# A one-layer language-model tower on one core: softmax weights scaled, then turned; the norm's variance from a Gram matrix

## The chip, the cores and the metric

One core of one Trainium2 chip runs the whole kernel in one launch. The metric is device time in microseconds. Five engines take part: TensorE (PE in the rows; PEld is its weight load), VectorE (DVE), ScalarE (ACT), GpSimd (POOL) and SyncE (SP), which here only issues DMAs.

## The reference

4096 tokens (16 rows of 256) pass an embedding with 75 features projected to 512, an attention layer with 16 heads on 4 KV heads (32 columns a head), and an FFN in which the best 4 of 64 low-rank experts are chosen for each token. All of it is fp32.

```python
h = (emb[x] @ W + b) * sqrt(512)
# attention, on layernorm(h); causal, window 256, sequences of 256
q, k, v = hn @ Wq, hn @ Wk, hn @ Wv          # 16, 4 and 4 heads of 32
w = softmax(q @ k.T / sqrt(32) + mask)
h = h + (w @ v) @ Wo
# ffn, on x = layernorm(h)
vecs = einsum('arh,bsh->bsar', A, x)         # 64 experts of rank 16
arrows = norm(vecs, axis=-1); idx = top_k(arrows, 4)
routes = one_hot(idx).sum(-2) / 4
v = einsum('bsa,bsar->bsr', routes, vecs)
delta = einsum('bsa,ajr,bsr->bsj', routes, B, v)
h = h + x @ W.T + bias + delta
```

## The kernel before, in words

The work is cut into 16 blocks of one sequence, 256 tokens, two tiles t of 128. Every fp32 product is made of three passes in fp32r, high times high, high times low, low times high; the helpers whose names end in `_hi` (ScalarE) and `_lo` (VectorE) split an operand into its two parts, and each pass with 512 columns is one matmul. Weights are loaded in six pieces at the start, split by `split(i)` and kept.

The loop runs over blocks as a software pipeline: iteration (b, f, n) does the attention of block b, the FFN of f = b - 1 and the embedding and q, k, v of n = b + 1. Iterations 0, 1 and the last two are written out, the others are a loop on each engine. Each engine has its own program, in which the steps stand in a fixed order written by hand; engines meet only through counting semaphores, and a wait holds everything behind it on its engine. DMAs are issued by SyncE in its own order.

A block's embedding: `gather` (GpSimd) fetches the tokens' rows, `e_turn` transposes them, `h0_product` (L917) projects them to h0, which `h0_out` and `h0_move` carry to SBUF, and `norm_stats` takes mean and variance of h0 from there. q and k are stacked by 24 DMAs a block (`stack`, L325 and L328) so that the three passes of a score fit into one product of 96 rows.

A block's attention makes the scores twice. First `score` (L986), 16 heads on two PSUM banks, each head two products of 256 columns; `maximum` (L674, L677) takes the row maxima with the mask on VectorE and frees the bank. `max_turn` (L997) transposes the maxima, which go by DMA as two more rows into the stacked q. Then `scores_t` (L1009 to L1025), for each of the four KV heads: the transposed scores of four heads with the maximum already subtracted by those rows, and products with a diagonal matrix that add the mask. `exps` (L515, L518) turns them into weights without normalising, `values` (L1046) multiplies with v and a second time with a column of ones, which gives the denominator for all 32 output columns; `normalise` (L692, L698) takes its reciprocal of 256 columns and multiplies. `out_chunk` (L1058) projects, `residual` (L710) adds h0 on VectorE, `norm_x` (L718) normalises for the FFN, `x_turn` transposes.

A block's FFN: `vec_chunk` (L1094, 16 chunks of three products), `square` on ScalarE, `norms`, `choose`, `strike`, `select`, `route_arrows` (L756) and `sum_arrows` (L763) on VectorE, `spread` (L429) on GpSimd, `u_turn` (L1125), `base_part` (L1107) and `delta_chunk` (L1138), `finish` (L777), `store`.

The output part of the loop body on TensorE before stands as

```python
scores_t(b, f, n, 2)
values(b, f, 1)
scores_t(b, f, n, 3)
values(b, f, 2)
values(b, f, 3)
for c in range(2):
    for t in range(TT):
        out_chunk(b, t, c)
```

## Time and profile before

| | |
|---|---|
| runs | 1005.37, 1005.83, 1005.83 us; median 1005.83 us |
| span of the profiled execution, first to last instruction | 1005.5 us |
| the profiled execution's own time | not listed apart from its span; the median of the runs is 0.3 us above the span |
| TensorE, VectorE, ScalarE, GpSimd busy | 944.2, 737.1, 326.1, 183.7 us |
| instructions | 18480 |
| HBM read, written | 9.60 MB, 8.39 MB |

Busy time counts an engine's instructions without register, branch and semaphore work. The ends of matmuls are modelled, so starts tell more than lengths. "Idle before" is the time an engine stood still ahead of a group, with the instruction that ended it. A group's line can be that of a helper. Names in rows leave out buffer numbers: q_stack<-k_stack and the like are output<-inputs.

### The profile page before, as it was taken

The page shows a single profiled execution, that of the slowest core. Times are in us where ns is not written, and L with a number is a line of the kernel's source. Part 1 is how long each engine was busy: PE and PEld are TensorE (multiplying, and loading weights), DVE is VectorE, ACT ScalarE, POOL GpSimd, SP SyncE. Part 2 cuts the span into 40 slices and gives each one's busy share as a digit, 9 for nine tenths or more (in the row PEclk, how much of TensorE's full clock was granted, in tenths as well). Part 3 has the DMA queues.
Part 4 walks back from the last instruction along what each step waited for, and adds up shares of the span by engine and source line. Part 5 has one row for each costly group of instructions (what it writes and reads, how often), then busy time and mean ns, then how long its engine had stood idle before and what let it go on. Part 6 is the DMA issues. An engine that isn't in the chain of part 4 may idle for free.

```text
span 1005.5 us, 18480 instructions
## 1 busy us (share of the span) xinstructions
PE 944.2 (94%) x6164; PEld 702.5 (70%) x6164; DVE 737.1 (73%) x1942; ACT 326.1 (32%) x603; POOL 183.7 (18%) x226
## 2 busy tenths in 40 slices
PE   4578999999999999999999999999999999999997
PEld 1447777676777767677776767777676777767666
DVE  3578878677786867778686777868677786867663
ACT  1363242433224243322424333252433315242311
POOL 2011211122111122211112221111222111122011
PEclk9678999999999999999999999999999999999999
DMA  5442113030210303021030302103030210303000
GB/s 166 98 157 64 28 24 81 6 89 15 64 37 17 85 4 89 15 62 38 15 86 6 89 15 59 41 12 84 10 89 15 57 43 10 82 15 90 13 11 21
DMA packets 36449, 50.28 MB, mean 50 GB/s; under 512 B 8032, under 2 KB 16224, under 8 KB 36428
## 3 DMA queue, kind: packets, MB, share of 16 engines
q1 hardware_dynamic: 35340, 48.70, 19.4%
q0 software_dynamic: 1088, 1.31, 0.7%
q8 instruction: 12, 0.20, 0.1%
q14 instruction: 9, 0.07, 0.0%
HBM read 9.60 MB, written 8.39 MB: 18 GB/s over the span
## 4 chain that ended last, share of the span: by engine, by line
PE 70%; DVE 16%; POOL 5%; issue 5%; ACT 2%; SPq 1%; DMA 1%; POOLq 0%; DVEq 0%; ACTq 0%
PE ps_acc L1138 15%; PE ps_vec L1094 11%; PE ps_vec L1046 8%; PE ps_pair L1058 6%; PE ps_acc L1107 6%; PE ps_pair L986 5%; PE ps_pair L1009 3%; DVE shared_a L718 3%; DVE v_sum L763 3%; PE ps_vec L917 3%; POOL shared_a L429 3%; DVE stats L712 2%; PE ps_turn L1072 2%; DVE shared_b L710 2%; POOL rstd L417 2%
## 5 line engine op out<-in xcount | busy, mean ns | idle before, releaser
L692 DVE RECIPROCAL rden<-ps_vec 128x256 f32<-128x256 f32 x64 | 112.5, 1757 | 74.5 <-PE ps_vec L1046 71.0
L986 PE MATMUL ps_pair<-k_stack,q_stack 96*128 96x256 f32 x512 | 111.5, 307 | 12.9 <-DVE row_max L677 6.6
L986 PEld LDWEIGHTS ps_pair<-k_stack,q_stack 96*128 96x128 f32 x512 | 89.2, 196 | 46.0 <-DVE row_max L677 24.4
L429 POOL TENSOR_TENSOR shared_a<-route,v_sum 128x1024 f32<-128x1024 f32 x32 | 61.9, 1934 | 316.9 <-DVE v_sum L763 316.9
L677 DVE CUSTOM_DVE_ANT_0 ps_pair<-ps_pair,mask 128x256 f32<-128x256 f32 x256 | 118.9, 464 | 0.0
L1138 PE MATMUL ps_acc<-bt_h,ut_h 128*128 128x512 f32 x256 | 107.4, 420 | 0.1
L515 ACT ACTIVATE prob<-ps_pair,mask 128x512 f32<-128x512 f32 x128 | 81.2, 684 | 81.1 <-PE ps_pair L1012 80.4
L1094 PE MATMUL ps_vec<-at_h,xt_h 128*128 128x512 f32 x256 | 105.9, 414 | 1.2 <-DVE xt_l L723 1.2
L1094 PE MATMUL ps_vec<-at_l,xt_h 128*128 128x512 f32 x256 | 102.0, 398 | 0.0
L1094 PE MATMUL ps_vec<-at_h,xt_l 128*128 128x512 f32 x256 | 101.8, 398 | 0.0
L1138 PE MATMUL ps_acc<-bt_l,ut_h 128*128 128x512 f32 x256 | 101.1, 395 | 0.0
L1138 PE MATMUL ps_acc<-bt_h,ut_l 128*128 128x512 f32 x256 | 100.9, 394 | 0.0
L674 DVE CUSTOM_DVE_ANT_0 ps_pair<-ps_pair,mask 128x128 f32<-128x128 f32 x256 | 76.5, 299 | 25.6 <-PE ps_pair L986 22.5
L539 ACT ACTIVATE shared_a<-ps_vec 128x512 f32<-128x512 f32 x64 | 38.4, 600 | 151.0 <-PE ps_vec L1094 80.0
L415 POOL TENSOR_SCALAR var_eps<-mean_var 128x1 f32<-128x1 f32 x32 | 7.3, 227 | 315.0 <-DVE mean_var L714 315.0
L763 DVE TENSOR_REDUCE v_sum<-shared_a 128x16 f32<-128x1024 f32 x32 | 60.9, 1904 | 0.6
L475 ACT ACTIVATE h_next<-ps_vec 128x512 f32<-128x512 f32 x32 | 19.1, 598 | 118.9 <-PE ps_vec L917 118.9
L1094 PEld LDWEIGHTS ps_vec<-at_h,xt_l 128*128 128x128 f32 x256 | 48.9, 191 | 11.9
L1094 PEld LDWEIGHTS ps_vec<-at_h,xt_h 128*128 128x128 f32 x256 | 48.9, 191 | 11.5 <-DVE xt_l L723 2.4
L1009 PE MATMUL ps_pair<-q_stack,k_stack 98*128 98x512 f32 x128 | 53.0, 473 | 3.5 <-DMA q_stack<-m_rows_l 3.5
L1138 PEld LDWEIGHTS ps_acc<-bt_h,ut_l 128*128 128x128 f32 x256 | 48.1, 188 | 11.5
L1107 PE MATMUL ps_acc<-wt_h,xt_h 128*128 128x512 f32 x128 | 52.2, 408 | 4.1 <-DVE shared_a L777 4.1
(155 smaller groups left out, 2047.3 us busy)
## 6 DMA issues: line engine op xcount, KB each, us to landing
q_stack<-q_h SPq DMA_DIRECT2D x128, 128.0 KB, 2.4
q_stack<-q_l SPq DMA_DIRECT2D x64, 128.0 KB, 2.4
out<-shared_a SPq DMA_DIRECT2D x32, 256.0 KB, 2.0
k_stack<-k_h SPq DMA_DIRECT2D x128, 32.0 KB, 1.9
shared_a<-a_t SPq DMA_DIRECT2D x2, 1024.0 KB, 5.2
k_stack<-k_l SPq DMA_DIRECT2D x64, 32.0 KB, 1.9
shared_a<-b_t SPq DMA_DIRECT2D x2, 1024.0 KB, 5.2
shared_b<-w_q SPq DMA_DIRECT2D x1, 1024.0 KB, 5.5
```

The source lines that it names most:

```text
L429: nc.gpsimd.tensor_tensor(u[:, :].rearrange("p (a r) -> p a r", r=R), route[:, :].unsqueeze(2).broadcast_to([P, NA, R]), v_sum[:, :].unsqu ...
L515: nc.scalar.activation(prob0[:, c % 2, 2 * i:2 * i + 2, :].rearrange("p g q -> p (g q)"), ps_pair[:, i, :], ACT.Exp, bias=ones[:, 0:1]).th ...
L674: nc.vector.tensor_tensor_reduce(out=ps_pair[:, n % 2, 0:P], in0=ps_pair[:, n % 2, 0:P], in1=mask[:, P:S], scale=1.0, scalar=-LARGEST, op0 ...
L677: nc.vector.tensor_tensor_reduce(out=ps_pair[:, n % 2, S:2 * S], in0=ps_pair[:, n % 2, S:2 * S], in1=mask[:, :], scale=1.0, scalar=-LARGES ...
L692: nc.vector.reciprocal(rden[:, :], od[:, S:2 * S]).then_inc(rden_ready, 1)
L763: nc.vector.tensor_reduce(out=v_sum[:, :], in_=routed[:, :].rearrange("p (a r) -> p r a", r=R), axis=AX.X, op=ALU.add).then_inc(vsum_ready, 1)
L986: mm = nc.tensor.matmul(ps_pair[:, n % 2, t * S:(t + 1) * S], q_stack[0:QSTACK, t, g, c, :], k_stack[0:QSTACK, c, :], start=True, stop=True)
L1009: nc.tensor.matmul(ps_pair[:, i, :], k_stack[0:STACK, c, 0:P], q_stack[0:STACK, :, 2 * i:2 * i + 2, c, :].rearrange("p t g q -> p g t q"), ...
L1046: mm = nc.tensor.matmul(od[rows, what * S + t * P:(what + 1) * S], lhs, rhs, start=(t == 0), stop=(t == 1), tile_position=(0, HD * g))
L1094: mm = nc.tensor.matmul(ps_vec[:, t + n, :], lhs[:, t, c, :], rhs[:, w], start=(c == 0 and j == 0), stop=(c == DC - 1 and j == 2))
L1107: nc.tensor.matmul(ps_acc[:, :], lhs[:, t, c, :], rhs[:, c * D:(c + 1) * D], start=(i == 0), stop=False)
L1138: mm = nc.tensor.matmul(ps_acc[:, :], lhs[:, k, :], rhs[:, w], start=False, stop=(k == RC - 1 and j == 2))
```

## The change

- The scores are made once. Scores carry the opposite sign (k is stored negated), VectorE takes the row minimum, and `exps` on ScalarE reads the same bank with scale -1 and the minimum as bias, per head one call of 128 and one of 256 columns, each with its row sum as a second output. The scores' bank is free only then. `expo`, the unnormalised weights of four heads, exists once.
- `inverse` (VectorE) takes the reciprocal of two heads' sums, `normalise` on GpSimd scales the weights by it in SBUF, `weight_turn` (TensorE) transposes them into one PSUM bank, three groups of four transposes a KV head, and `prob_out` (ScalarE) copies each group to SBUF. `values` has only the product with v. `scores_t`, `max_turn`, the m rows, their DMAs and the wide reciprocal are gone.
- The variance of h0 comes from `gram`, the 76x76 Gram matrix of the centred embedding weights, made once: `gram_product` and `variance`. h0 itself is no longer made.
- The residual is made in PSUM: `residual` on TensorE writes the embedding product into ps_vec, `out_chunk` accumulates the projection on it. `keep` (GpSimd) copies the split embedding for that. `h1_out` copies the sum to SBUF, `norm_x` and the statistics read PSUM.
- `out_chunk`, `x_turn` and the last `values` of a block move into the next iteration, and the steps of all five programs stand in a new order.

The core of the diff:

```diff
+        expo = work[:, 0:3 * D].rearrange("p (g n) -> p g n", g=GROUP)
+        prob0 = work[:, 3 * D:5 * D].rearrange("p (g q) -> p g q", g=GROUP)
+        prob1 = work[:, 5 * D:6 * D].rearrange("p (g q) -> p g q", g=GROUP)
+        gram = sb("gram", [P, EA])
...
-def stack_max(b):
-    for slot, (part, ready) in enumerate(((m_rows_h, mh_ready), (m_rows_l, ml_ready))):
-        after_apart(sp, ready, b, 1, 1)
-        row = q_stack[QSTACK + slot:QSTACK + slot + 1, :, :, :, :]
-        sp.dma_start(row.rearrange("o t g c q -> o (t g c) q").bitcast(F32),
-                     part[:, :].bitcast(F32)).then_inc(m_stacked, 16)
...
+def keep(b):
+    after_apart(pool, res_done, b - 1, TT, TT)
+    after_apart(pool, etl_ready, b, 1, 1)
+    nc.gpsimd.tensor_copy(ek_h[:, :], et_h[:, :])
+    nc.gpsimd.tensor_copy(ek_l[:, :], et_l[:, :]).then_inc(kept, 1)
+def normalise(b, h):
+    c, g = heads[h]
+    after_apart(pool, inv_ready, b, HEADS // 2, h // 2 + 1)
+    nc.gpsimd.tensor_scalar(expo[:, g, 0:P], expo[:, g, 0:P], row_inv[:, c, g, 0:1], None, ALU.mult)
+    nc.gpsimd.tensor_scalar(expo[:, g, P:3 * P], expo[:, g, P:3 * P], row_inv[:, c, g, 1:2], None,
+                            ALU.mult).then_inc(norm_ready, 1)
...
-def exps(b, c):
-    after(act, pv_done, b, KV, c - 1)
-    for i in range(2):
-        after(act, st_done, b, 3 * KV, 3 * c + i + 1)
-        nc.scalar.activation(prob0[:, c % 2, 2 * i:2 * i + 2, :].rearrange("p g q -> p (g q)"),
-                             ps_pair[:, i, :], ACT.Exp, bias=ones[:, 0:1]).then_inc(exp_ready, 1)
-    after(act, st_done, b, 3 * KV, 3 * c + 3)
-    nc.scalar.activation(prob1[:, c % 2, :, :].rearrange("p g q -> p (g q)"), ps_small[:, :], ACT.Exp,
-                         bias=ones[:, 0:1]).then_inc(exp_ready, 1)
+def exps(b, h):
+    c, g = heads[h]
+    after_apart(act, tp_done, b, 3 * KV, 3 * c)
+    after_apart(act, min_ready, b, HEADS, h + 1)
+    nc.scalar.activation(expo[:, g, 0:P], ps_s[:, h % 2, 0:P], ACT.Exp, scale=-1.0,
+                         bias=row_min[:, c, g, 0:1], accum_out=row_sum[:, c, g, 0:1])
+    nc.scalar.activation(expo[:, g, P:3 * P], ps_s[:, h % 2, S:2 * S], ACT.Exp, scale=-1.0,
+                         bias=row_min[:, c, g, 1:2],
+                         accum_out=row_sum[:, c, g, 1:2]).then_inc(exp_ready, 1)
+def prob_out(b, c, j):
+    if j == 0:
+        after(act, pv_done, b, KV, c)
+    act.wait_ge(tp_done, b * (3 * KV) + 3 * c + j + 1)
+    dst = prob0[:, 2 * j:2 * j + 2, :] if j < 2 else prob1[:, :, :]
+    nc.scalar.copy(dst.rearrange("p g q -> p (g q)"), ps_t[:, :]).then_inc(prob_ready, 1)
+def h1_out(b, t):
+    after(act, hb_ready, b - 1, TT, t + 1)
+    act.wait_ge(stats2_ready, b * TT + t + 1)
+    nc.scalar.copy(h1[:, t, :], ps_vec[:, t, :]).then_inc(h1_ready, 1)
-def h0_out(b):
-    after(act, h0_moved, b, TT, 0)
-    for t in range(TT):
-        after(act, h0_done, b, TT, t + 1)
-        nc.scalar.mul(h0_next[:, t, :], ps_vec[:, 0, :], ROOT).then_inc(h0_ready, 1)
-def h0_move(b):
-    after(act, h0_ready, b, TT, TT)
-    for t in range(TT):
-        after(act, h1_ready, b - 1, TT, t + 1)
-        nc.scalar.copy(h0[:, t, :], h0_next[:, t, :]).then_inc(h0_moved, 1)
-def m_hi(b):
-    after(act, mt_done, b, 1, 1)
-    nc.scalar.mul(m_rows_h[:, :], ps_vec[0:TT * HEADS, 0, 0:P], -1.0).then_inc(mh_ready, 1)
...
-def normalise(b, c):
-    od = ps_vec[:, 2 - c % 2, :]
-    after(dve, pv_done, b, KV, c + 1)
-    after(dve, o_ready, b, KV, c)
-    nc.vector.reciprocal(rden[:, :], od[:, S:2 * S]).then_inc(rden_ready, 1)
-    if c > 0:
-        o_lo(b, c - 1)
-    after(dve, otl_ready, b, KV, c - 1)
-    after(dve, rden_ready, b, KV, c + 1)
-    nc.vector.tensor_tensor(o_t[:, c % 2, :], od[:, 0:S], rden[:, :], ALU.mult).then_inc(o_ready, 1)
-def norm_stats(b):
-    for t in range(TT):
-        after(dve, h0_ready, b, TT, t + 1)
-        nc.vector.bn_stats(stats[:, t, :], h0_next[:, t, :]).then_inc(dve_attn, 1)
-    for t in range(TT):
-        after_apart(dve, dve_attn, b, TT, t + 1)
-        nc.vector.bn_aggr(mean_var[:, t, :], stats[:, t, :]).then_inc(mv_ready, 1)
+def variance(b):
+    after_apart(dve, y_done, b, 1, 1)
+    for t in range(TT):
+        nc.vector.tensor_tensor_reduce(out=ps_turn[:, :][:, t * EA:(t + 1) * EA], in0=ps_turn[:, :][:, t * EA:(t + 1) * EA],
+                                       in1=e_tok[:, t, :], scale=1.0, scalar=0.0, op0=ALU.mult, op1=ALU.add,
+                                       accum_out=var[:, t:t + 1]).then_inc(var_ready, 1)
+def inverse(b, c, p):
+    pair = slice(2 * p, 2 * p + 2)
+    after(dve, exp_ready, b, HEADS, GROUP * c + 2 * p + 2)
+    nc.vector.reciprocal(row_inv[:, c, pair, :].rearrange("p g t -> p (g t)"),
+                         row_sum[:, c, pair, :].rearrange("p g t -> p (g t)")).then_inc(inv_ready, 1)
-def residual(b, t):
-    after(dve, hb_ready, b - 1, TT, t + 1)
-    after(dve, h0_moved, b, TT, t + 1)
-    after(dve, wo_done, b, TT, t + 1)
-    nc.vector.tensor_tensor(h1[:, t, :], ps_pair[:, t, :], h0[:, t, :], ALU.add).then_inc(h1_ready, 1)
-    after(dve, h1_ready, b, TT, t + 1)
+def stats(b, t):
+    after(dve, wo_done, b, TT, t + 1)
+    nc.vector.bn_stats(stats2[:, t, :], ps_vec[:, t, :]).then_inc(stats2_ready, 1)
+    after_apart(dve, stats2_ready, b, TT, t + 1)
+    nc.vector.bn_aggr(mean_var2[:, t, :], stats2[:, t, :]).then_inc(mv2_ready, 1)
...
-def scores_t(b, f, n, c):
-    if c == 0:
-        after(pe, m_stacked, b, n_mrow, n_mrow)
-    for i in range(2):
-        if c > 0:
-            after(pe, exp_ready, b, 3 * KV, 3 * (c - 1) + i + 1)
-        nc.tensor.matmul(ps_pair[:, i, :], k_stack[0:STACK, c, 0:P],
-                         q_stack[0:STACK, :, 2 * i:2 * i + 2, c, :].rearrange("p t g q -> p g t q"),
-                         start=True, stop=True)
-        nc.tensor.matmul(ps_pair[:, i, :].rearrange("p (g q) -> p g q", g=2)[:, :, 0:P], ident_b[:, :],
-                         mask_t[:, :].unsqueeze(1).broadcast_to([P, 2, P]), start=False, stop=True,
-                         skip_group_check=True).then_inc(st_done, 1)
-    if c > 0:
-        after(pe, exp_ready, b, 3 * KV, 3 * c)
-    elif f is not None:
-        after(pe, utl_ready, f, 2 * TT, 2 * TT)
-    elif n is not None:
-        after(pe, etl_ready, n, 1, 1)
-    nc.tensor.matmul(ps_small[:, :], k_stack[0:STACK, c, P:S], q_stack[0:STACK, 1, :, c, :],
-                     start=True, stop=False)
-    nc.tensor.matmul(ps_small[:, :], ident_b[:, :], mask_t[:, :].unsqueeze(1).broadcast_to([P, GROUP, P]),
-                     start=False, stop=True).then_inc(st_done, 1)
+def weight_turn(b, c, j):
+    pe.wait_ge(norm_ready, b * HEADS + GROUP * c + (2 * j + 2, 4)[j == 2])
+    after(pe, prob_ready, b, 3 * KV, 3 * c + j)
+    for i in range(4):
+        g, part = (2 * j + i // 2, i % 2) if j < 2 else (i, 2)
+        mm = nc.tensor.transpose(ps_t[:, i * P:(i + 1) * P], expo[:, g, part * P:(part + 1) * P], ident[:, :])
+    mm.then_inc(tp_done, 1)
 def values(b, c):
-        after(pe, o_ready, b, KV, c - 1)
-    od = ps_vec[:, 2 - c % 2, :]
-    for what in range(2):
-        for t in range(TT):
-            for g in range(GROUP):
-                rows = slice(HD * g, HD * (g + 1))
-                lhs = v_tok[:, t, HD * c:HD * (c + 1)] if what == 0 else ones[:, :]
-                rhs = prob0[:, c % 2, g, :] if t == 0 else prob1[:, c % 2, g, :]
-                mm = nc.tensor.matmul(od[rows, what * S + t * P:(what + 1) * S], lhs, rhs,
-                                      start=(t == 0), stop=(t == 1), tile_position=(0, HD * g))
-    mm.then_inc(pv_done, 1)
+    ps = (ps_turn[:, :], ps_o[:, :], ps_turn[:, :], ps_o[:, :])[c]
+    for t in range(TT):
+        for g in range(GROUP):
+            rows = slice(HD * g, HD * (g + 1))
+            rhs = prob0[:, g, :] if t == 0 else prob1[:, g, :]
+            mm = nc.tensor.matmul(ps[rows, t * P:S], v_tok[:, t, HD * c:HD * (c + 1)], rhs,
+                                  start=(t == 0), stop=(t == 1), tile_position=(0, HD * g))
+    mm.then_inc(pv_done, 1)
-def score(b, n):
+def score(b, h):
-        after(pe, h1_ready, b - 1, TT, n + 1)
-        after(pe, max_ready, b, HEADS, n - 1)
+    after(pe, exp_ready, b, HEADS, h - 1)
-def h0_product(b, t):
-    tok = slice(t * P, (t + 1) * P)
-    passes(ps_vec[:, 0, :], [(et_h[:, tok], et_l[:, tok], we_h[:, :], we_l[:, :])]).then_inc(h0_done, 1)
+def gram_product(b):
+    pe.wait_ge(etf_ready, b + 1)
+    free((xl_ready, b - 2, TT, 2), (var_ready, b - 1, TT, TT))
+    for t in range(TT):
+        mm = nc.tensor.matmul(ps_turn[:, :][:, t * EA:(t + 1) * EA], et[0:EA, t * P:(t + 1) * P], gram[0:EA, :],
+                              start=True, stop=True)
+    mm.then_inc(y_done, 1)
+def residual(b, t):
+    pe.wait_ge(kept, b + 1)
+    tok = slice(t * P, (t + 1) * P)
+    for j, (lhs, rhs) in enumerate(((ek_h, we_h), (ek_h, we_l), (ek_l, we_h))):
+        mm = nc.tensor.matmul(ps_vec[:, t, :], lhs[:, tok], rhs[:, :], start=(j == 0), stop=False)
+    mm.then_inc(res_done, 1)
...
```

SyncE's loop body:

```diff
-if f is not None:
-    store(f, 0)
-if b is not None:
-    stack_max(b)
-if n is not None:
-    stack(n, 0)
-if f is not None:
-    store(f, 1)
-if n is not None:
-    for j in range(1, KV):
-        stack(n, j)
+if ffn:
+    store(f, 0)
+    store(f, 1)
+if more:
+    stack(n, 0)
+    stack(n, 1)
+    stack(n, 2)
+    stack(n, 3)
```

What the order shows. First TensorE in the loop body, before: the end of the third KV head's attention (ps_small holds the last scores, prob the weights, mask the column of ones).

```order
L1023 MATMUL ps_small<-q_stack,k_stack 128x512
L1025 MATMUL ps_small<-mask_t,ident_b 128x512
L1046 MATMUL ps_vec<-prob,v_tok 32x256 x4
L1046 MATMUL ps_vec<-prob,v_tok 32x128 x4
L1046 MATMUL ps_vec<-prob,mask 32x256 x4
L1046 MATMUL ps_vec<-prob,mask 32x128 x4
```

TensorE in the loop body with the change, at the first transposes of the second KV head (L1011 is `score`, L1020 `weight_turn` into ps_t from work, L1039 `values`, L1136 `delta_chunk`):

```order
L1011 MATMUL ps_s<-k_stack,q_stack 128x256 x2
L233 REGISTER_ALU
L1020 MATMUL ps_t<-ident,work 128x128 x4
L1039 MATMUL ps_turn<-work,v_tok 32x256 x4
L1039 MATMUL ps_turn<-work,v_tok 32x128 x4
L1136 MATMUL ps_acc<-bt_h,ut_h 128x512
L1136 MATMUL ps_acc<-bt_l,ut_h 128x512
L1136 MATMUL ps_acc<-bt_h,ut_l 128x512
```

The second scores and the products with mask are gone; a score and a group of transposes stand ahead of `values`, whose first KV head this is, and delta's products behind it.

ScalarE in the loop body, before, at the third KV head (L515 and L518 are exponentials of 512 columns):

```order
L515 ACTIVATE prob<-ps_pair,mask 128x512
L267 REGISTER_ALU
L518 ACTIVATE prob<-ps_small,mask 128x512
L524 CAST q_h<-o_t 128x256
L486 CAST e_h<-ps_turn 76x256
```

ScalarE with the change, at the border from the second to the third KV head (L504 is `prob_out`, L513 `o_hi`, L467 `e2_hi`, L493 and L495 `exps`):

```order
L504 COPY work<-ps_t 128x512
L233 ISA
L513 CAST ot_h<-ps_turn 128x256
L233 ISA
L467 CAST e_h<-ps_o 76x256
L233 REGISTER_ALU x2
L493 ACTIVATE work,row_sum<-ps_s,row_min 128x128
L495 ACTIVATE work,row_sum<-ps_s,row_min 128x256
```

Where three exponentials stood together, each head's two now follow copies of turned weights, and the head's exponentials stand behind them in the queue.

GpSimd in the loop body, before, from its first step (L429 is `spread`, L409 and L411 the norm's power):

```order
L429 TENSOR_TENSOR shared_a<-route,v_sum 128x1024
L267 ISA
L409 TENSOR_SCALAR var_eps<-mean_var 128x2
L267 REGISTER_ALU
L411 TENSOR_TENSOR rstd<-var_eps,minus_half 128x2
```

GpSimd with the change, around its second `spread` (L393; L370 and L371 are `normalise`):

```order
L370 TENSOR_SCALAR work<-work,row_inv 128x128
L371 TENSOR_SCALAR work<-work,row_inv 128x256
L233 REGISTER_ALU
L393 TENSOR_TENSOR shared_a<-route,v_sum 128x1024
L233 REGISTER_ALU
L370 TENSOR_SCALAR work<-work,row_inv 128x128
L371 TENSOR_SCALAR work<-work,row_inv 128x256
```

Between the two calls of `spread` and behind them stand the scalings of the weights, 16 heads in a block.

## Rows read from the trace of the kernel before

**Rows 1.** Page, busy time, share of the span and instructions of each engine.
```profile
PE 944.2 (94%) x6164; PEld 702.5 (70%) x6164; DVE 737.1 (73%) x1942; ACT 326.1 (32%) x603; POOL 183.7 (18%) x226
```

**Rows 2.** Busy time of each engine in one middle block, then clock, DMA share, GB/s.
```profile
381.70:440.50 58.80, 57.50 (x385) 43.12 (x384) 44.68 (x121) 19.48 (x37) 11.21 (x13) 1.00 0.19 44
```

**Rows 3.** Line 997, once per block (first and last start), then its block 1.
```profile
L997 PE MATMUL ps_vec<-ident,row_max x16: 272/280/286, 56.8 to 941.6; 128*32 128x128 f32 x16
...
118.86 0.28 PE L997 MATMUL ps_vec<-ident,row_max 128*32 128x128 f32 x1
```

**Rows 4.** Timeline of TensorE: first score; first products of stages 1 and 16.
```profile
37.55 0.80 PE L986 MATMUL ps_pair<-k_stack,q_stack 96*128 96x256 f32 x2 [1.06 <-DMA q_stack<-q_l]
...
85.92 0.80 PE L1094 MATMUL ps_vec<-at_h,xt_h 128*128 128x512 f32 x1 [1.18 <-DVE xt_l L723]
...
968.63 0.50 PE L1094 MATMUL ps_vec<-at_h,xt_h 128*128 128x512 f32 x1
```

**Rows 5.** Timeline of TensorE around the third KV head: start us, us, line.
```profile
422.49 0.48 PE L1009 MATMUL ps_pair<-q_stack,k_stack 98*128 98x512 f32 x1
...
423.85 0.86 PE L1046 MATMUL ps_vec<-prob,v_tok 128*32 128x256 f32 x16
424.53 0.83 PE L1046 MATMUL ps_vec<-prob,mask 128*32 128x256 f32 x16
425.29 0.50 PE L1009 MATMUL ps_pair<-q_stack,k_stack 98*128 98x512 f32 x1
```

**Rows 6.** Chain that ended last, TensorE's part of a block: start us, us, line.
```profile
457.83 0.44 PE ps_turn L1125 x4
458.27 0.24 PE ps_pair L986 x2
...
461.93 1.41 PE ps_acc L1138 x6
```

**Rows 7.** Groups of VectorE by line: busy us, mean ns, idle before.
```profile
L692 DVE RECIPROCAL rden<-ps_vec 128x256 f32<-128x256 f32 x64 | 112.5, 1757 | 74.5 <-PE ps_vec L1046 71.0
...
L698 DVE TENSOR_TENSOR o_t<-ps_vec,rden 128x256 f32<-128x256 f32 x64 | 26.7, 417 | 1.8 <-DVE q_l L702 0.2
...
L718 DVE TENSOR_SCALAR shared_a<-shared_b,mean_var,rstd 128x512 f32<-128x512 f32 x32 | 32.8, 1025 | 21.3 <-POOL rstd L417 21.3
...
L710 DVE TENSOR_TENSOR shared_b<-ps_pair,shared_b 128x512 f32<-128x512 f32 x32 | 21.9, 686 | 16.9 <-PE ps_pair L1058 16.9
```

**Rows 8.** Timeline of VectorE, the maxima of two heads back to back.
```profile
410.37 0.30 DVE L674 CUSTOM_DVE_ANT_0 ps_pair<-ps_pair,mask 128x128 f32<-128x128 f32 x1
410.96 0.34 DVE L674 CUSTOM_DVE_ANT_0 ps_pair<-ps_pair,mask 128x128 f32<-128x128 f32 x1
```

**Rows 9.** Groups of ScalarE by line.
```profile
L515 ACT ACTIVATE prob<-ps_pair,mask 128x512 f32<-128x512 f32 x128 | 81.2, 684 | 81.1 <-PE ps_pair L1012 80.4
...
L518 ACT ACTIVATE prob<-ps_small,mask 128x512 f32<-128x512 f32 x64 | 44.1, 689 | 0.3 <-PE ps_small L1025 0.2
...
L546 ACT CAST ut_h<-ps_turn 128x512 fp32r<-128x512 f32 x32 | 18.8, 586 | 85.6 <-PE ps_turn L1125 83.6
...
L508 ACT ACTIVATE m_rows_h<-ps_vec 32x128 fp32r<-32x128 f32 x16 | 4.2, 263 | 2.9 <-PE ps_vec L997 2.9
```

**Rows 10.** Groups of GpSimd by line.
```profile
L429 POOL TENSOR_TENSOR shared_a<-route,v_sum 128x1024 f32<-128x1024 f32 x32 | 61.9, 1934 | 316.9 <-DVE v_sum L763 316.9
...
L409 POOL TENSOR_SCALAR var_eps<-mean_var 128x2 f32<-128x2 f32 x16 | 3.7, 229 | 118.7 <-DVE mean_var L643 118.7
...
L377 POOL MEMSET mask<- 128x256 f32 x1 | 0.3, 318 | 0.0
```

**Rows 11.** DMA issues on SyncE's queue; below them the page's time to landing.
```profile
439.85 0.53 SPq L325 DMA_DIRECT2D k_stack<-k_h  x1
...
443.03 0.60 SPq L328 DMA_DIRECT2D q_stack<-q_l  x1
...
q_stack<-q_h SPq DMA_DIRECT2D x128, 128.0 KB, 2.4
```

1199 lines of the change are left out of this document (688 added, 511 removed).

## The prediction

> **What bounds the kernel now.** I read the page first: TensorE is busy 94% of the span, VectorE 73%, ScalarE 32%, GpSimd 18% [rows 1]. A busy TensorE says little by itself, so I took one middle block by windows: of 58.80 us TensorE works 57.50, VectorE 44.68, ScalarE 19.48 and GpSimd 11.21, at granted clock 1.00, which is the 2.4 GHz level [rows 2]. So TensorE sets the period, the second engine has 14 us to spare, the other two are mostly idle. The period is regular: line 997 runs once per block, at 118.86 us in block 1 and at 941.6 us in the last, (941.6 - 118.86) / 14 = 58.77 us [rows 3]. For the sum I cut the span by stages: the first product of stage 1 starts at 85.92 us, that of the last stage (no block in attention any more) at 968.63 us, so 85.9 + 15 x 58.85 + 36.9 = 1005.5 us [rows 4]. The median of the runs shown is 1005.83 us; the sum is made on the span, and the 0.3 us around it is added at the end. About 0.2% (2 us) is what a measurement of this kernel can tell from no change.
>
> **What leaves TensorE, per block.** The transposed scores go: four KV heads, each from 422.49 to 423.85, 1.36 us [rows 5], together 5.4 us. The transpose of the row maxima goes too, one of the four that take 0.44 us, 0.11 us [rows 6]. The second set of products with the column of ones goes: both sets last from 423.85 to 425.29, half of it is 0.72 us [rows 5], four times 2.9 us. Removed: 8.4 us.
>
> **What comes to TensorE, per block.** Twelve groups of four transposes of the scaled weights. The same form, four fp32 transposes of 128x128, takes 0.44 us up to the next score [rows 6]: 5.3 us. The Gram product is two small fp32 products with 76 columns; I take 0.3 us, between nothing and 0.44 us, the price of four transposes that stream more columns [rows 6]. The embedding products are six before (for h0) and six after (for the residual, ahead of the output projection), and the 16 scores, the router, base and delta products are the same in number. Net: 8.4 - 5.6 = 2.8 us less per block, if the waits stay what they are.
>
> **VectorE** loses four reciprocals of 1.757 us and four products of 0.417 us, 8.7 us, and the two residual adds of 0.686 us, 1.4 us [rows 7]. The normalisation of the FFN's input (1.025 us in the mean) now reads PSUM and is priced as the PSUM add, 0.686 us [rows 7], 0.7 us less per block. It gains eight reciprocals of four columns and two products of 76 columns with a sum; both lie under 0.6 us each by the two-part maximum of one head, 0.59 us [rows 8], and I take 0.25 us, 2.5 us. From 44.7 us it comes to some 36 us, no bound.
>
> **ScalarE** loses its 12 exponentials per block, (81.2 + 44.1) / 16 = 7.8 us [rows 9], and gets 16 heads x two exponentials with a row sum. A copy of 512 columns takes 0.586 us, one of 128 takes 0.263 us, so 0.84 ns a column; the biased exponential of 512 is 0.10 us above the copy [rows 9]. That makes 0.36 and 0.47 us, 0.83 us a head. The read of the sum has no row on ScalarE: at the low end it is hidden, as VectorE's is (both parts and both reads of a head start within 0.59 us [rows 8]); at the high end each costs ScalarE's shortest row, 0.263 us [rows 9]. So 0.83 to 1.35 us; I take 1.0, nearer to the low end, since VectorE's reads are the nearest kin. 16.0 us, and 12 copies of turned weights at 0.586 us, 7.0 us. The copies for h0 (four of 512 columns) become two, and one of 76 partitions comes: 1 us less. 19.5 - 7.8 + 16 + 7 - 1 = 33.7 us (to 39 at the high end): no bound in throughput.
>
> **GpSimd** gets the scaling: per head 128 and 256 columns. A tensor_scalar of two columns takes 0.229 us; a column costs between (0.318 - 0.229) / 256 = 0.35 ns and (1.934 - 0.229) / 1024 = 1.67 ns [rows 10]: 0.6 to 1.1 us a head. I take 1.0, since the row that also streams from SBUF is the dear one. 16 us, plus two copies of 256 columns, 1 us: 28 us of 56.
>
> **The waits.** Scores wait now for the exponential of the head two before, not for its maximum, and the unnormalised weights have one buffer, so a KV head's first exponential waits for the last transpose of the one before. This ring from last transpose to last transpose costs: two exponentials 2.0 us (their minima are done); the third and fourth follow at 1 us each once their scores and minima are through (0.24 us [rows 6] and 0.59 us [rows 8] behind the exponential two before, so 4.1 us in all); the small reciprocal 0.25; two scalings 2.0; transpose, copy, transpose 0.44 + 0.59 + 0.44; four hand-overs, an estimated 0.15 us each. 8.4 us, times four 34 us per block. It runs beside TensorE's products, and the new order spreads it over the block. What stands between its steps on ScalarE and VectorE comes on top: squares, splits, router sums. Some 10 us of ScalarE's (33.7 - 16 - 7) and 26 us of VectorE's (36 less 16 x 0.59). Following the queues row by row I find roughly half of these 36 on the ring, so 52 of 56 us: tight, with TensorE arriving up to half a microsecond early at some scores and scaled weights. I add 0.4 us a block. Period: 58.85 - 2.8 + 0.4 = 56.4 us.
>
> **At the block's edge** the 24 stacking DMAs now stand behind both stores on SyncE's queue. The six of a KV head issue from 439.85 to 443.63 and the last lands 2.4 us after its issue starts [rows 11], so 5.6 us. With the last sum and the store's issue, an estimated 1.3 us, the first score can start 6.9 us after the block before ends; TensorE has 24 of the 27 output and residual products ahead of it, 24 x 0.235 [rows 6], plus the last values (0.72) and two groups of transposes (0.66), 7.0 us. Covered with nothing to spare; if not, the excess falls on every block.
>
> **Start and end.** Setup is longer by the first weight split ahead of block 0's embedding, which I put at 1.8 us: first score at 37.55 + 1.8 = 39.4 us [rows 4]. Stage 0 took 85.92 - 37.55 = 48.4 us; now it is four rings, 34 us, with three weight splits and queue stalls between, less the output projection: 45 us taken (40 to 52). One split moves into stage 1, and its products start cold: 4 us. The last stage gains the projection: 27 products x 0.235, the last values and the wait for the norm, 7.9 us: 44.8 us. Sum: 39.4 + 45 + 4 + 15 x 56.4 + 44.8 = 979.2 us, 979.5 with what lies around it.
>
> **Rivals.**
> 1. **The waits vanish.** The old block has 1.3 us idle [rows 2] and the new order may remove it and the 0.4 us: 56.4 - 1.7 = 54.7, total 954 us. Against it: ring and block are close.
> 2. **Half given back.** Exponential and scaling at the high ends (1.35, 1.1): the ring is 9.9 us, 40 per block, 58 with half of the 36; period 57.6 to 58.2, total 998 to 1007. Only 2.8 us are to be lost.
> 3. **The ring becomes the bound (slower).** The place is ScalarE's queue between a KV head's last transpose and the next one's exponentials. It decides once ring plus inserted work passes 58.85 us: 25 of the 36 us on the ring at my prices, 19 of 36 at the high ones. With 20 at the high ones: 60 us, 133 + 900 = 1033 us. For it: every queue is in order and one late scaling holds a copy, which holds the next exponential. Against it: TensorE has filler products between nearly all of its waits.
> 4. **The clock falls.** 48 more transposes per block; if they let the clock drop to 1.2 GHz in a quarter of the block, 14 us of work take 28: 979 + 210 = 1189 us. Against it: the middle block has transposes too and the granted clock is 1.00 throughout [rows 2, 6]. The Trainium skill, TensorE: Matmul & The Clock Gate, "Part 4: PE-mode transpose", says that transposes do not count as activity; by that rule this rival holds only where they stand without products between, and here products do.
>
> **How the numbers follow.** Forecast 0.62, first rival 0.08, second 0.16, third 0.13, fourth 0.01. The likeliest case alone runs from 962 to 994 us (period 0.8 us either way, start 4 us). The range takes in the second rival to 1003 us and leaves out the first and the last two: 960 to 1003 us. Faster by over 0.2%: 0.62 + 0.08 + 0.14 = 0.84; within: 0.02; slower: 0.14. Predicted 979 us.
>
> **What the profile after would show.** The scores at 16 heads, spaced over the whole block; twelve transpose groups near 0.44 us; period near 56.4 us; ScalarE near 34, VectorE near 36 and GpSimd near 28 us per block; stage 1 starting near 84 us. Wrong if exponentials cost over 1.2 us a head, if scalings cost over 1.1 us, if TensorE's idle time in a block passes 3 us, with ScalarE or GpSimd as releaser, or if the granted clock leaves 1.00.

## The result and the profile after

| | before | after |
|---|---|---|
| median of the runs, us | 1005.75 (1005.37 to 1005.83, 4 runs) | 1045.10 (1044.60 to 1045.77, 4 runs) |
| ratio | | 1.0385, interval 1.0373 to 1.0398 |
| profiled execution, us | | 1044.94, span 1043.1 |

The kernel became 3.9% slower; 979 us was predicted. A run's time lies 1.8 us above its span, not 0.3 us as was taken ahead of the result; the comparisons with the sum below are made on spans. The page's busy times of after, beside [rows 1]:

```profile
PE 925.7 (89%) x5588; PEld 717.1 (69%) x5588; DVE 585.6 (56%) x1896; ACT 505.6 (48%) x1596; POOL 574.2 (55%) x766
```

TensorE works 18.5 us less and the span is 37.6 us longer, so it stands still longer. By windows, one middle block from Gram product to Gram product, beside [rows 2]:

```profile
410.88:471.75 60.87, 56.10 (x350) 43.75 (x348) 35.23 (x118) 30.70 (x99) 35.60 (x48) 1.00 0.18 42
```

VectorE came to 35.2 us (predicted 36), ScalarE to 30.7 (33.7), GpSimd to 35.6 (28); the granted clock stayed at 1.00, the 2.4 GHz level, with twelve more groups of transposes. TensorE stands still 4.8 us of the block, where [rows 2] had 1.3. The groups by line say who ends these waits. Two of GpSimd, one of TensorE, two of ScalarE:

```profile
L370 POOL TENSOR_SCALAR work<-work,row_inv 128x128 f32<-128x128 f32 x256 | 155.0, 605 | 275.2 <-DVE row_inv L717 274.4
L371 POOL TENSOR_SCALAR work<-work,row_inv 128x256 f32<-128x256 f32 x256 | 236.3, 923 | 0.0
...
L1020 PE MATMUL ps_t<-ident,work 128*128 128x128 f32 x768 | 125.4, 287 | 74.7 <-POOL work L371 70.9 <-ACT work L504 2.3
...
L493 ACT ACTIVATE work<-ps_s,row_min 128x128 f32<-128x128 f32 x256 | 96.5, 377 | 86.0 <-DVE row_min L710 56.7
...
L495 ACT ACTIVATE work<-ps_s,row_min 128x256 f32<-128x256 f32 x256 | 122.8, 480 | 0.0
```

The scaling of a head takes 0.605 + 0.923 = 1.53 us, a pair of heads 3.06; the transposes wait 70.9 us in all for it. The exponentials, 0.86 us a head, are not dear. TensorE's timeline shows six waits in the block. The five longest have the scaling as releaser and take 4.2 us together; the sixth, at the block's edge, ends with VectorE's normalised input of the FFN:

```profile
414.00 0.65 PE L1020 MATMUL ps_t<-ident,work 128*128 128x128 f32 x4 [0.64 <-POOL work L371]
...
422.51 0.65 PE L1020 MATMUL ps_t<-ident,work 128*128 128x128 f32 x4 [0.83 <-POOL work L371]
...
438.64 0.65 PE L1020 MATMUL ps_t<-ident,work 128*128 128x128 f32 x4 [1.24 <-POOL work L371]
...
446.80 0.66 PE L1020 MATMUL ps_t<-ident,work 128*128 128x128 f32 x4 [0.51 <-POOL work L371]
...
449.83 0.65 PE L1020 MATMUL ps_t<-ident,work 128*128 128x128 f32 x4 [0.98 <-POOL work L371]
...
460.02 0.66 PE L1075 MATMUL ps_turn<-ident,shared_a 128*128 128x128 f32 x4 [0.39 <-DVE shared_a L736]
```

How the longest of them comes about stands in GpSimd's timeline, pairs 8/9 and 10/11 with the FFN's spread between:

```profile
432.15 0.60 POOL L370 TENSOR_SCALAR work<-work,row_inv 128x128 f32<-128x128 f32 x1
432.73 0.92 POOL L371 TENSOR_SCALAR work<-work,row_inv 128x256 f32<-128x256 f32 x1
433.62 1.94 POOL L393 TENSOR_TENSOR shared_a<-route,v_sum 128x1024 f32<-128x1024 f32 x1
435.53 0.61 POOL L370 TENSOR_SCALAR work<-work,row_inv 128x128 f32<-128x128 f32 x1
436.11 0.93 POOL L371 TENSOR_SCALAR work<-work,row_inv 128x256 f32<-128x256 f32 x1
```

VectorE has the reciprocals of heads 10 and 11 ready at 433.8, but the spread holds GpSimd until 435.53. Their scaling ends at 438.5, the transposes start at 438.64. The page's chain that ended last tells the same for the whole span:

```profile
PE 45%; POOL 27%; issue 11%; DVE 10%; ACT 4%; DMA 1%; POOLq 1%; SPq 0%; ACTq 0%; DVEq 0%
```

For the comparison with the sum, TensorE's first score and the first products of stage 1 and of the last stage, beside [rows 4]:

```profile
39.02 0.58 PE L1011 MATMUL ps_s<-k_stack,q_stack 96*128 96x256 f32 x1 [3.78 <-DMA q_stack<-q_l]
...
87.99 0.49 PE L1061 MATMUL ps_vec<-wo_h,ot_h 128*128 128x512 f32 x1
...
998.15 0.39 PE L1061 MATMUL ps_vec<-wo_h,ot_h 128*128 128x512 f32 x1
```

First score 39.0 us (predicted 39.4), stage 0 49.0 (45), then 15 periods in 910.2 us (850 with the 4 us of a cold start), last stage 45.0 (44.8). Stage 0 by windows, before and after:

```profile
37.55:85.92 48.37, 34.88 (x245) 24.20 (x245) 34.83 (x98) 19.27 (x29) 3.99 (x7) 0.75 0.40 120
```

```profile
39.02:87.99 48.97, 32.33 (x158) 23.22 (x159) 23.49 (x89) 28.10 (x87) 27.15 (x37) 0.57 0.44 126
```

In this stage, which has no FFN, the mean granted clock was 0.57 after the change against 0.75 before: TensorE ran for more of it at the 1.2 GHz level.

### The profile page after: what moved, and what is told of

It is laid out like the page before. It is cut to its first block, busy times and chain, and to the rows that moved or that the text cites. A ratio compares the mean times of both kernels' runs of the same rounds, so it can differ in the third digit from the quotient of the medians.

```text
span 1043.1 us, 20138 instructions
## 1 busy us (share of the span) xinstructions
PE 925.7 (89%) x5588; PEld 717.1 (69%) x5588; DVE 585.6 (56%) x1896; ACT 505.6 (48%) x1596; POOL 574.2 (55%) x766
## 4 chain that ended last, share of the span: by engine, by line
PE 45%; POOL 27%; issue 11%; DVE 10%; ACT 4%; DMA 1%; POOLq 1%; SPq 0%; ACTq 0%; DVEq 0%
POOL work L371 16%; PE ps_vec L1095 13%; POOL work L370 8%; PE ps_acc L1136 8%; PE ps_t L1020 7%; PE ps_vec L1061 5%; PE ps_s L1011 2%; PE ps_acc L1107 2%; PE ps_turn L1075 2%; PE ps_vec L951 1%; DVE shared_a L736 1%; PE ps_o L1039 1%; PE ps_turn L1039 1%; DVE stats L727 1%; DVE xt_l L741 1%
## 5 line engine op out<-in xcount | busy, mean ns | idle before, releaser
L370 POOL TENSOR_SCALAR work<-work,row_inv 128x128 f32<-128x128 f32 x256 | 155.0, 605 | 275.2 <-DVE row_inv L717 274.4
L371 POOL TENSOR_SCALAR work<-work,row_inv 128x256 f32<-128x256 f32 x256 | 236.3, 923 | 0.0
L504 ACT COPY work<-ps_t 128x512 f32<-128x512 f32 x192 | 113.5, 591 | 229.2 <-PE ps_t L1020 201.9
L1020 PE MATMUL ps_t<-ident,work 128*128 128x128 f32 x768 | 125.4, 287 | 74.7 <-POOL work L371 70.9
L1020 PEld LDWEIGHTS ps_t<-ident,work 128*128 128x128 f32 x768 | 88.4, 144 | 119.5 <-issue 78.4
L493 ACT ACTIVATE work<-ps_s,row_min 128x128 f32<-128x128 f32 x256 | 96.5, 377 | 86.0 <-DVE row_min L710 56.7
L495 ACT ACTIVATE work<-ps_s,row_min 128x256 f32<-128x256 f32 x256 | 122.8, 480 | 0.0
L1011 PE MATMUL ps_s<-k_stack,q_stack 96*128 96x256 f32 x512 | 113.4, 310 | 9.5 <-ACT work L495 5.7
L710 DVE CUSTOM_DVE_ANT_0 ps_s<-ps_s,mask 128x256 f32<-128x256 f32 x256 | 118.9, 465 | 0.0
L1011 PEld LDWEIGHTS ps_s<-k_stack,q_stack 96*128 96x128 f32 x512 | 88.3, 196 | 34.9 <-ACT work L495 17.3
L1136 PE MATMUL ps_acc<-bt_h,ut_h 128*128 128x512 f32 x256 | 109.0, 426 | 0.0
L1136 PE MATMUL ps_acc<-bt_h,ut_l 128*128 128x512 f32 x256 | 101.3, 396 | 0.0
L1136 PE MATMUL ps_acc<-bt_l,ut_h 128*128 128x512 f32 x256 | 101.0, 394 | 0.0
L393 POOL TENSOR_TENSOR shared_a<-route,v_sum 128x1024 f32<-128x1024 f32 x32 | 62.0, 1937 | 17.3 <-DVE v_sum L773 17.3
```

What stands on the lines that cost most here:

```text
L370: nc.gpsimd.tensor_scalar(expo[:, g, 0:P], expo[:, g, 0:P], row_inv[:, c, g, 0:1], None, ALU.mult)
L371: nc.gpsimd.tensor_scalar(expo[:, g, P:3 * P], expo[:, g, P:3 * P], row_inv[:, c, g, 1:2], None, ALU.mult).then_inc(norm_ready, 1)
L393: nc.gpsimd.tensor_tensor(u[:, :].rearrange("p (a r) -> p a r", r=R), route[:, :].unsqueeze(2).broadcast_to([P, NA, R]), v_sum[:, :].unsqu ...
L493: nc.scalar.activation(expo[:, g, 0:P], ps_s[:, h % 2, 0:P], ACT.Exp, scale=-1.0, bias=row_min[:, c, g, 0:1], accum_out=row_sum[:, c, g, 0:1])
L495: nc.scalar.activation(expo[:, g, P:3 * P], ps_s[:, h % 2, S:2 * S], ACT.Exp, scale=-1.0, bias=row_min[:, c, g, 1:2], accum_out=row_sum[:, ...
L504: nc.scalar.copy(dst.rearrange("p g q -> p (g q)"), ps_t[:, :]).then_inc(prob_ready, 1)
```

## The experiments

Line numbers of the rows are those of each kernel. Every run stands beside runs of the kernel before on the same chip, with medians of 1004.5 to 1006.3 us. "Period" is the distance between the starts of two middle stages, and "a pair" is the scaling of two heads, which one reciprocal serves. Runs without an interval are one execution.

**1. What the waits belong to: the engine and the price.** Theory A: the waits come from the scaling's price on GpSimd. Theory B: they come from the single buffer and the exponentials behind it, whoever scales.

scale_on_vector, in `inverse` on VectorE, with `normalise` on GpSimd gone:

```diff
+after_apart(dve, inv_ready, b, HEADS // 2, 2 * c + p + 1)
+for g in (2 * p, 2 * p + 1):
+    nc.vector.tensor_scalar(expo[:, g, 0:P], expo[:, g, 0:P], row_inv[:, c, g, 0:1], None, ALU.mult)
+    nc.vector.tensor_scalar(expo[:, g, P:3 * P], expo[:, g, P:3 * P], row_inv[:, c, g, 1:2], None,
+                            ALU.mult).then_inc(norm_ready, 1)
```

> The scaling of a pair of heads moves from GpSimd to VectorE, right behind the pair's reciprocal; all else stays in its order. Theory A (the scaling's 1.5 us a head on GpSimd is what the transposes wait for): VectorE's two products cost an estimated 0.65 us a head (the 128x128 minimum's 0.30 us plus the 128x256 copies' 0.4), a pair is ready 1.3 us behind its reciprocal in place of 3.0; VectorE rises from 35.2 to some 46 us a block, the 4.8 us of idle time on TensorE fall to 0.5 to 1.5, the period from 60.8 to 57 us, the total to 985 us (970 to 1000). Theory B (the single buffer of unnormalised weights and ScalarE's exponentials behind it are the limit, whoever scales): period not under 59.5, total 1020 or more. Theory C (the new order loses its time at the block's edge or in stage 0): the idle time in mid-block stays away but the total stays over 1010 with waits at the first scores.

1019.62 us, ratio 1.0143 (1.0116 to 1.0171), period 59.47 us. It is faster than the change and 1.4% slower than the kernel before, far from 985: outside theory A's range and on theory B's lower bound. Theory C has no support: the scores' waits for DMAs are 3.8 us in all, as in the change. The product of 128 columns takes 0.377 us in the mean but 0.285 in the median, that of 256 columns 0.346: 0.63 us a head by the median, as expected. Groups of TensorE and one of ScalarE show other waits:

```profile
L1022 PE MATMUL ps_t<-ident,work 128*128 128x128 f32 x768 | 119.6, 279 | 11.8 <-DVE work L719 8.6 <-ACT work L501 3.1
...
L1013 PE MATMUL ps_s<-k_stack,q_stack 96*128 96x256 f32 x512 | 113.5, 310 | 25.0 <-ACT work L492 21.2 <-DMA q_stack<-q_l 3.8
...
L1097 PE MATMUL ps_vec<-at_h,xt_h 128*128 128x512 f32 x256 | 109.5, 428 | 17.8 <-DVE shared_a L768 14.2 <-DVE bt_l L793 1.8 <-DVE xt_l L743 0.8
...
L490 ACT ACTIVATE work<-ps_s,row_min 128x128 f32<-128x128 f32 x256 | 95.4, 373 | 166.1 <-DVE row_min L707 113.7 <-PE ps_t L1022 52.3
```

The transposes hardly wait any more; the scores wait 21.2 us for exponentials, the exponentials 113.7 us (56.7 in the change) for their minima on VectorE, and the router's products 14.2 us for `route_arrows` (L768), also on VectorE. Minima and `route_arrows` now stand behind the scaling in its queue; the wait moved to what is queued behind.

Part of it is neither queue nor price. Once a block a scaling of 128 columns meets GpSimd's spread and takes 1.86 us where the others take 0.27 to 0.29; VectorE's row, then GpSimd's:

```profile
358.23 1.86 DVE L718 TENSOR_SCALAR work<-work,row_inv 128x128 f32<-128x128 f32 x1
```

```profile
358.07 1.94 POOL L390 TENSOR_TENSOR shared_a<-route,v_sum 128x1024 f32<-128x1024 f32 x1 [11.70 <-DVE v_sum L775]
```

All 15 long ones of the 256 (1.86 to 2.04 us) end with the spread. Three of TensorE's five waits of a block, 1.87 of 3.1 us, follow within 7 us of its start. No run took the two apart, so what VectorE's queue alone would cost stays open.

scale_third, GpSimd with 64 and 128 of the columns, so that half of the weights stay unscaled:

```diff
-expo[:, g, 0:P], expo[:, g, 0:P]
+expo[:, g, 0:64], expo[:, g, 0:64]
...
-expo[:, g, P:3 * P], expo[:, g, P:3 * P]
+expo[:, g, P:P + 128], expo[:, g, P:P + 128]
```

> Only 64 and 128 of the 128 and 256 columns of each head are scaled (half of the weights stay unscaled; nothing else changes), so that a head costs an estimated 2 x 0.29 + 192 x 2.48 ns = 1.05 us on GpSimd, which is the price that the prediction took (1.0). Theory A: the idle time goes as the prediction had it, period 57 us, total 985 to 1000. Theory B: under 15 us gained in all, 1030 or more. If the total comes below 975, the waits cost more than the idle time shows.

962.75 us, period 55.69 us. The price was as wanted:

```profile
L371 POOL TENSOR_SCALAR work<-work,row_inv 128x128 f32<-128x128 f32 x256 | 154.5, 604 | 0.0
L370 POOL TENSOR_SCALAR work<-work,row_inv 128x64 f32<-128x64 f32 x256 | 114.0, 445 | 307.7 <-DVE row_inv L717 306.8
```

1.05 us a head, the prediction's price, and the total falls by 82 us into the prediction's range. This decides for A against B. A's range (985 to 1000) was missed too, by 22 us: the waits cost more than the idle time shows, as the expectation had named for a total below 975.

scale_three_pieces, one fixed cost more per head (`P:3 * P` as `P:2 * P` and `2 * P:3 * P`):

> The scaling of the 256 columns is cut into two of 128, so that a head's scaling pays one more fixed cost: 3 x 0.605 = 1.82 us in place of 1.53, the same result. Theory A: every one of the 8 pairs of a block is 0.6 us later and GpSimd sets five or more of the waits: some 3 us more a block, total 1075 to 1095. Theory B: a later pair is covered by the wait for the exponentials, within 10 us of 1045.

1100.10 us, period 64.18 us: the price of a pair rose by 0.58 us and the block by 3.3 us, 70% of 8 x 0.58. The total is 5 us above A's range and far from B's, so B as a cause apart from the price is out.

scale_as_tensor_tensor, for each pair of heads:

```diff
+two = slice(g, g + 2)
+nc.gpsimd.tensor_tensor(expo[:, two, 0:P], expo[:, two, 0:P],
+                        row_inv[:, c, two, 0:1].broadcast_to([P, 2, P]), ALU.mult)
+nc.gpsimd.tensor_tensor(expo[:, two, P:3 * P], expo[:, two, P:3 * P],
+                        row_inv[:, c, two, 1:2].broadcast_to([P, 2, 2 * P]), ALU.mult).then_inc(norm_ready, 2)
```

> GpSimd scales a pair of heads by two tensor_tensor products with the reciprocals broadcast along the columns (256 and 512 columns) in place of four tensor_scalar instructions. If this form costs what the spread of the FFN costs (1.937 us for 1024 columns, 0.23 fixed, 1.67 ns a column), a pair takes 0.66 + 1.08 = 1.74 us in place of 3.06. Theory A: period 57.5 us, total 985 to 1005. If the form costs 2.5 ns a column as well, a pair takes 2.5 us and the total is 1020 to 1035. Theory B: 1030 or more at either price.

952.71 us, ratio 0.9471 (0.9446 to 0.9496): the same products on the same engine and in the same place, and 5.3% faster than the kernel before. A pair takes 1.65 us. The total is 32 us below A's range of 985 to 1005, again in the direction of scale_third. GpSimd's two groups, then one middle block by windows:

```profile
L375 POOL TENSOR_TENSOR work<-work,row_inv 128x512 f32<-128x512 f32 x128 | 133.0, 1039 | 0.0
L373 POOL TENSOR_TENSOR work<-work,row_inv 128x256 f32<-128x256 f32 x128 | 78.7, 615 | 339.4 <-DVE row_inv L722 339.4
```

```profile
354.70:409.95 55.25, 54.80 (x349) 43.99 (x348) 34.97 (x117) 30.71 (x100) 24.58 (x31) 1.00 0.20 46
```

TensorE works 54.80 of 55.25 us. It is the bound again, with 2.7 us less work than in [rows 2]. Of the 1.41 us a pair that this form saves, 0.77 us are the fixed parts of four instructions (0.29 each) against two (0.19 each), and 0.64 us are 768 columns at 2.48 against 1.66 ns.

**2. The price itself and its floor.**

scale_by_constant, `row_inv[...]` replaced by 0.25:

> Asks what the dear 2.48 ns a column belong to. The weights are multiplied by the constant 0.25 in the instruction in place of the reciprocal of the row's sum read from SBUF (so the normalisation is left out). If the per-row operand makes it dear, the two instructions fall towards the tensor_tensor's slope (0.19 + 128 x 1.66 ns = 0.40 and 0.61 us), a pair costs 2.0 us and the total is 955 to 965. If the form itself is dear, 605 and 923 ns stay and the total is 1045.

```profile
L371 POOL TENSOR_SCALAR work<-work 128x256 f32<-128x256 f32 x256 | 220.4, 861 | 0.0
L370 POOL TENSOR_SCALAR work<-work 128x128 f32<-128x128 f32 x256 | 136.9, 535 | 281.9 <-DVE row_inv L717 281.9
```

1013.28 us, period 58.87 us; neither of the two cases. The slope stays, (861 - 535) / 128 = 2.55 ns a column; only some 65 ns an instruction go with the operand in memory. The form is dear, not its operand.

scale_sixteen (`0:16` and `P:P + 16`, the other columns stay unscaled):

> Only 16 and 16 of the 128 and 256 columns of each head are scaled (seven eighths and more are left out): 2 x 0.33 = 0.65 us a head, 1.3 us a pair. The period was 64.18 us at 3.65 us a pair, 60.87 at 3.06, 55.69 at 2.10 and 55.24 at 1.65. Theory A: below 2 us a pair the scaling hides, so 55.0 to 55.3 us and a total of 945 to 952. If the ring still binds: another 0.5 us or more a block, total 940 or less.

953.48 us, period 55.30 us at 1.32 us a pair: no faster than at 1.65. The period is in theory A's range, the total 1.5 us above it: below some price the scaling is hidden. All six prices on GpSimd:

| price of a pair, us | 1.32 | 1.65 | 2.10 | 2.79 | 3.06 | 3.64 |
|---|---|---|---|---|---|---|
| period, us | 55.30 | 55.24 | 55.69 | 58.87 | 60.87 | 64.18 |

Up to 1.65 us the scaling hides and at 2.10 it costs 0.45 us; above that each microsecond of a pair costs 4.6 to 7.4 us of a block's possible 8.

scale_on_scalar, in `prob_out(b, c, j)` ahead of the copies j = 0 and 1:

```diff
+after_apart(act, inv_ready, b, HEADS // 2, 2 * c + p + 1)
+for g in (2 * p, 2 * p + 1):
+    nc.scalar.activation(expo[:, g, 0:P], expo[:, g, 0:P], ACT.Copy, scale=row_inv[:, c, g, 0:1])
+    nc.scalar.activation(expo[:, g, P:3 * P], expo[:, g, P:3 * P], ACT.Copy,
+                         scale=row_inv[:, c, g, 1:2]).then_inc(norm_ready, 1)
```

> ScalarE scales a pair of heads with four Copy activations with the reciprocal as scale, ahead of the first and second copy of the turned weights; GpSimd scales nothing. At the price of the exponentials, 0.38 and 0.48 us, a pair costs 1.7 us as the tensor_tensor form does, but in ScalarE's queue, which rises from 31 to 45 us a block. If only the price of the scaling matters: 955 to 970. If the engine's queue matters as it did on VectorE (1.0 to 1.3 us a pair there, and yet 59.5 us a block): the squares, splits and exponentials behind it come later, 985 to 1040.

1150.39 us, period 67.3 us in the mean of twelve, worse than every case I had named, though a pair takes only 2 x (0.409 + 0.510) = 1.84 us. The transposes wait 152.3 us for it:

```profile
L1026 PE MATMUL ps_t<-ident,work 128*128 128x128 f32 x768 | 132.2, 299 | 154.6 <-ACT work L500 152.3 <-ACT work L510 2.3
```

By the written order the first scaling of a KV head stands right ahead of the copy of its turned weights, behind the exponentials of all four heads, so it begins when its result is already due. ScalarE also has 11 us more work a block (41.8 us for 30.7), and the granted clock fell to the 1.2 GHz level for 3.4 us about once a block (mean 0.97 in the block from 384.63), where the other versions stay at 1.00 in their middle blocks but for one such stretch in scale_on_vector and one in spread_buffer_turns. How the 6.4 us over the change divide among place, load and clock was not measured. What is shown is that a low price at another place in an in-order queue does not help by itself.

**3. How the price becomes waiting time, with the scaling left at 3.06 us a pair.** A1: the scaling is only late against the written order. A2: the steps from exponentials over scaling, transposes and copies back to the one buffer form a full ring.

turns_later, five groups of `weight_turn` each behind one to three more chunks, for example:

```diff
-                    weight_turn(b, 1, 0)
                     values(b, 0)
                 if ffn:
                     delta_chunk(f, 0, 0)
                     delta_chunk(f, 0, 1)
                 if attn:
+                    weight_turn(b, 1, 0)
```

> The scaling stays as it is; on TensorE the five groups of transposes that wait in a block (second of KV head 0, first of KV head 1, second of KV head 2, first and second of KV head 3) each move behind one to three more chunks of products, 0.7 to 1.4 us later. Theory A1 (GpSimd's scaling is only late, and the hand-written order asks for it too early): the 4.2 us that these waits take are covered, period 57 us, total 985 to 1000. Theory A2 (the ring of exponentials, scaling, transposes and the one buffer is full, each KV head has to wait for the one before): what one wait gives up the next takes, since the next KV head's exponentials start as late as the last transposes; period 60 us or more, total 1030 to 1050.

1022.66 us, period 59.43 us, between the two cases. The period fell by 1.4 us, a third of the 4.2 us of waits. In a block two waits for the scaling stay, of 0.61 and 0.98 us, and a score waits 0.53 us for an exponential where none did. TensorE's idle time fell by 2.0 us, but the same instructions show 0.5 us more busy time (56.6 us); why stays open.

buffer_apart, with `spare` the first half of h1, and its waits for `hb_ready` and, in `h1_out`, for `tp_done`:

```diff
+def wide(c, g):
+    return spare[:, g, :] if g < 2 and c % 2 else expo[:, g, P:3 * P]
...
-after_apart(act, tp_done, b, 3 * KV, 3 * c)
+after_apart(act, tp_done, b, 3 * KV, 3 * c - 2 if g < 2 else 3 * c)
```

> Tests the buffer as a link of the ring, with the scaling at its 3.06 us a pair and all orders unchanged. The 256-column part of heads 0 and 1 of KV heads 1 and 3 gets memory of its own (the part of h1 that is free by then), so the exponentials of a KV head's first two heads wait only for the first group of transposes of the KV head before, not for the last. Theory A2 (a full ring through the one buffer): the exponentials of heads 8, 9, 12 and 13, which now start right behind the third group of transposes (0.95 and 0.72 us of ScalarE's idle time), start 1 to 2 us earlier and so does all behind them: period 58.5 to 59.8 us, total 1010 to 1030. Theory A1 (only late against the written order): the buffer is no link, 1040 to 1046.

1032.66 us, period 60.25 us. Between the two cases: the buffer is a link, but gives back 0.6 us where A2 expected 1.1 to 2.4.

buffer_apart_turns_later, the edits of both:

> The memory apart and the later transposes together. The later transposes alone gave 1.43 us a block (59.43). If the ring is what binds, the slack that the memory apart opens can be used by the later transposes: more than the sum of both, period 56.5 to 58 us, total 975 to 1000. If they take the same time away: 58.5 us or more, total 1008 or more.

1004.85 us, period 58.27 us, 2.6 us less than the change where the two alone gave 2.06. It is a bit more than the sum and falls between the two cases, 0.3 us above the range that a binding ring was given.

spread_behind, the queue on GpSimd, with the transposes of pair 10/11 ahead of `u_turn(f, 1, 0)` on TensorE and their copy ahead of `ut_hi(f, 1, 0)` on ScalarE:

```diff
-                if ffn:
-                    spread(f, 1)
                 if attn:
                     normalise(b, 10)
                     normalise(b, 11)
+                if ffn:
+                    spread(f, 1)
```

> Tests the share of GpSimd's in-order queue, with the scaling as in the change. In the block read, the reciprocals of heads 10 and 11 are ready at 433.8 us, but the spread of the FFN (1.94 us) stands ahead of their scaling, which starts at 435.53; the transposes then wait 1.24 us. Here the scaling of heads 10 and 11 stands ahead of the spread, and the transposes ahead of the two groups that turn the spread's output. If the queue costs what that wait shows, up to 1.24 us a block go: period 59.6 us, total 1024. If the wait moves to the turning of the spread's output or to the next KV head: 60.3 or more, total 1036 or more.

1042.33 us, period 60.60 us: the second case. TensorE's timeline of a block shows 1.24 us of wait turned into 0.15 + 0.54 us, and the next KV head's waits unchanged (0.54 and 0.97 us, 0.51 and 0.98 in the change):

```profile
436.45 0.65 PE L1020 MATMUL ps_t<-ident,work 128*128 128x128 f32 x4 [0.15 <-POOL work L371]
...
438.35 0.65 PE L1126 MATMUL ps_turn<-ident,shared_a 128*128 128x128 f32 x4 [0.54 <-POOL shared_a L393]
...
445.86 0.65 PE L1020 MATMUL ps_t<-ident,work 128*128 128x128 f32 x4 [0.54 <-POOL work L371]
```

spread_buffer_turns, the edits of all three, with `u_turn(f, 1, 0)` and `u_turn(f, 1, 1)` behind the later `weight_turn(b, 2, 1)`:

> Spread behind, memory apart and transposes later, all three, with the scaling still at 3.06 us a pair. Memory apart and later transposes gave 58.27 us a block. Theory A (the price is the cause, and the three places only pass it on): 57 to 58.2 us, total 985 to 1003, still far over the 55.24 of the tensor_tensor form. If schedule and buffers were the cause and not the price: 55.5 us or less, total below 965.

1018.39 us, period 59.08 us: outside theory A's range (57 to 58.2) and far from the other case (55.5 or less). It is slower than without the third edit, since the turn of the spread's output now waits 0.91 us a block. No schedule that I tried carries the price; the best of them stays 3.0 us a block above the tensor_tensor form.

**4. What the block consists of once the price is right.**

tensor_tensor_product_back, in `values` behind the product with v:

```diff
+mm = nc.tensor.matmul(ps[rows, S + t * P:2 * S], mask[:, 0:HD], rhs,
+                      start=(t == 0), stop=(t == 1), tile_position=(0, HD * g))
```

> With the tensor_tensor scaling, the removed second set of eight products of a KV head is put back, with a column of zeros, into columns that nobody reads. If TensorE's work is what the block now consists of, a block rises by what the set took in the kernel before: the two sets 5.62 us a block there, the one 3.16 now, so 2.5 us (the prediction said 2.9); total 952.7 + 16 x 2.5 = 993. If other waits take over, less: under 975.

994.66 us, period 57.83 us: 2.58 us more a block, and 42 in all. TensorE works 57.39 us of the block, 2.59 us more: its work counts one to one again.

tensor_tensor_buffer_apart, the edits of buffer_apart on scale_as_tensor_tensor:

> The tensor_tensor scaling with the memory apart. TensorE already stands still for only 0.37 us of 55.25 a block, so the blocks stay at 55.2; the stage without an FFN (39.8 us, at rings of 10 us each) may gain 1 to 3 us: total 949 to 953.

**944.47 us, ratio 0.9397 (0.9378 to 0.9416)**, the fastest version: period 54.91 us, and 38.3 us from the first score to stage 1, where 39.8 were. It is 4.5 us below the expected range: the blocks, which were to stay at 55.2 us, became 0.3 us shorter.

tensor_tensor_turn_later, on top of tensor_tensor_buffer_apart, on TensorE:

```diff
-                    x_turn(f, 0)
                 if more:
                     e_turn(n)
                 if attn:
                     score(b, 0)
                 if ffn:
+                    x_turn(f, 0)
```

> The tensor_tensor scaling with the memory apart (54.91 us a block), and the one wait left in a block, 0.36 us ahead of the first transposes of the FFN's input, is covered by putting the embedding's transposes and the first score ahead of them. 0.2 to 0.4 us a block: total 939 to 942. If the first score's DMAs are not there so early, a wait of theirs comes instead: 944 or more.

957.95 us, ratio 0.9528 (0.9512 to 0.9544), period 55.76 us: the second case, 13.5 us slower than without this edit. The one wait, 0.37 us, became two:

```profile
473.46 0.50 PE L1025 MATMUL ps_s<-k_stack,q_stack 96*128 96x256 f32 x2 [0.70 <-DMA q_stack<-q_l]
...
475.88 0.50 PE L1110 MATMUL ps_vec<-at_h,xt_h 128*128 128x512 f32 x1 [0.54 <-DVE xt_l L755]
```

The first score's DMAs had indeed nothing to spare at the block's edge, as the prediction worked out for the change's own order.

## Why the prediction was wrong

- **The step that failed** is GpSimd's price, "0.6 to 1.1 us a head, I take 1.0". It is 1.53. The slope was taken from the spread, a tensor_tensor with broadcast inputs, 1.67 ns a column, and the fixed part from a tensor_scalar of two columns [rows 10]. For the spread's own form the two are right: (1039 - 615) / 256 = 1.66 ns a column and 0.19 us fixed. A tensor_scalar takes (923 - 605) / 128 = 2.48 ns a column and 0.29 us fixed. The row of the slope had another form than the instruction priced, and the upper bound had no margin for that. At the predicted price the kernel runs in 962.75 us, at this one in 1045.1.
- **A second step failed with it, the ring's slack.** With the measured prices (a scaling 1.53 us, a head's exponentials 0.81) the prediction's own ring takes 8.4 + 1.06 - 0.76 = 8.7 us, four of them 35, and with the 18 us between the steps 53: by that sum the period stays TensorE's 56.4 us. Measured, the scaling already costs 0.45 us a block at 2.10 us a pair, and each microsecond more costs (60.87 - 55.69) / 0.96 = 5.4 us, where the ring has one pair of scalings for each of four KV heads. So the right price in that sum would not have given the slowdown. GpSimd's own queue was left out of it, for one: the spread ahead of heads 10 and 11. Moving it gave only 0.3 us, and which other term is short stays open. The 0.15 us of a hand-over, for which the prediction names no row, is not it: from the scaling's end (437.59 + 0.92 = 438.51) to the transposes (438.64) are 0.13 us.
- **What follows from it was seen, and priced too low a chance.** The third rival (0.13) said: in-order queues, one late scaling holds a copy, the next exponentials, the ring becomes the bound; 60 us a block and 1033 us. Measured 60.87 and 1045.1. It was worked out at the high ends of both prices, ScalarE's 1.35 and GpSimd's 1.1; the one that was passed was GpSimd's, while ScalarE stayed at its low end. Its number was near in part by luck, since its prices were not the measured ones, and it put the place in ScalarE's queue, where the waits end with GpSimd. Of my signs for "wrong", two came true: scalings over 1.1 us a head, and TensorE idle over 3 us a block with GpSimd as releaser.
- **At the prediction's price the prediction holds**: scale_third has a span of 960.9 us against a sum of 979.2. Term by term: first score 37.0 us for 39.4; stage 0 43.4 for 45; the cold start 3.1 for 4; period 55.69 for 56.4, 10.7 us in 15; the last period 52.9, 2.8 us less than the others, since no next block's q, k and v are made there (TensorE works 52.2 us for 55.2), which the sum left out. Together 18.4 us less; with 0.2 us more in the last stage, about the 18.3 of difference.
- **The same terms against the change itself** (1043.1 for 979.2): first score -0.4, stage 0 +4.0, no cold start to be seen (-4.2), 15 x (60.86 - 56.4) = +66.9, last period -2.5, last stage +0.1. That the first score came out near is luck: the 1.8 us of added setup have no row, no run shows them, and the runs with the change reach their first score anywhere from 36.5 to 39.0 us, against 37.55 before. For stage 0, whose low clock the 45 us did not have, the rows show 0.57 at this price, 0.62 in scale_third (43.4 us) and 0.72 in the tensor_tensor form (39.8 us); how much of the 4 us is clock and how much waits was not separated.
- **TensorE's work** was right: 57.5 - 2.8 = 54.7 us predicted, 54.80 measured where nothing waits. The removed second set was put at 2.9 us and costs 2.58. With the waits TensorE shows 56.10 us for the same instructions. Part of these 1.3 us are rows ahead of a wait: a product's row lasts 0.40 us although its successor can start after 0.235, so each wait hides another 0.17 us, with five waits 0.8 us; where the rest is was not settled.
- **VectorE's load** was right (35.2 for 36), ScalarE's 3 us too high: a head's two exponentials with the reads of their sums follow the next head's 0.81 us apart where 1.0 was taken, 16 x 0.19 = 3.0 us. The low end of the prediction was right, since each read, a row of its own of some 0.2 us, overlaps the next exponential:

```profile
428.54 0.37 ACT L493 ACTIVATE work<-ps_s,row_min 128x128 f32<-128x128 f32 x1 [0.95 <-PE ps_t L1020]
428.80 0.19 ACT L493 ACTIVATION_READ_ACCUMULATOR work<-ps_s,row_min 128x1 f32 x1
...
429.35 0.36 ACT L493 ACTIVATE work<-ps_s,row_min 128x128 f32<-128x128 f32 x1
```

- **The ring** was right in kind, too small in size. It begins to bind between 1.65 and 2.10 us a pair. Its links were measured one by one: lateness 1.4 us a block, the one buffer 0.6, the place of the spread 0.3. How the other 3 us of the 5.6 spread over the queues stays open; a second buffer for all four heads needs more memory than is free and was not tried.
- **The first rival** (waits vanish, 954 us) is what the tensor_tensor form does, 952.7 us. The **fourth** (clock) didn't come in the blocks, where the granted clock stayed at 1.00; in stage 0 it was lower than before, as said.

## What to carry to other kernels

Price a new instruction from a row of the same form on the same engine; where there is none, the upper bound must go well beyond the nearest row, since two forms that do the same multiplication differed by 1.85 times here (3.06 and 1.65 us). And put a clearly dearer price into the sum by itself: if no slowdown comes out, as here, ask what the sum has left out. When a step enters a ring that is worked out to be nearly full, ask at which price of that step the ring binds, and give the slower case the chance that this price is exceeded: 2 us a pair decided over -5% or +4%. And before a change is given up, look for the same arithmetic in another form: here the restructuring was right and one instruction's form hid it.

## What the hardware showed that I had not expected

- GpSimd, 128 partitions, fp32 in SBUF: tensor_scalar with one scalar per partition 331, 445, 604 and 923 ns for 16, 64, 128 and 256 columns; with a constant 535 and 861 ns for 128 and 256; tensor_tensor with a broadcast second operand 615 and 1039 ns for 256 and 512. With two full operands (the bias sum of 512 columns) it takes 1276 ns. The Trainium skill, GPSIMD Engine Reference, "4.1 Engine selection", calls one-input operations roughly line rate there and two-input ones about twice slower than VectorE's; by that rule the tensor_scalar would have been the cheaper form. The rows show the reverse, and they decide.
- On GpSimd these durations hardly move: the 128-column scaling took 597 to 627 ns over all 256 executions, with VectorE busy for 56% of the span.
- On VectorE the same two instructions take 285 and 346 ns in the median (128 and 256 columns), but the 15 that met GpSimd's spread were held to its end, 1.86 to 2.04 us. Even so the kernel with them is slower than with GpSimd's 0.83 us a head: VectorE has 8 us more work a block (43.2 us, 35.2 in the change), 1.6 of them this hold, and the minima and `route_arrows` stand behind.
